# Where TensorE makes the output projection of a tile: ahead of the transposes of the convolution and ffn inputs, or behind them

## What was changed

In steps 2 to 7 of rounds 1 to 7, TensorE issues the six matmuls of `project` behind the transposes of `cz` into TC and of `fz` into TF; before, it issued them ahead of both. Step 0, step 1 and round 8 stay. Nothing else changes: the same instructions, buffers and semaphores, 42 times in another order.

```diff
-                    if r.end(k) and k > 0:
+                    if r.end(k) and (k == 1 or (k > 1 and not r.layers)):
                         project()
                     dense = r.end_mm(k)
                     if r.ffn_first(k):
...
                         z_conv()
                     if r.ffn(k) and not r.ffn_first(k):
                         z_ffn()
+                    if r.end(k) and k > 1 and r.layers:
+                        project()
                     if dense and not r.ffn_first(k):
                         end_half(0, VC // 2 if r.last(k) else 0)
```

## The computation

```python
def reference(x, ...):
    h = tok(x, W, b)                               # 4 gathered rows of 1024 and a bias
    h = h + attn(layernorm(h), ...)
    return h + ffn(layernorm(h), ...)              # (1024 x 1024 + low rank)

def attn(x, ...):
    h = x @ Win.T + bin
    for layer in range(4):
        y = silu(layernorm(h) * l1w + l1b)
        h = h + sconv(y, ...) * scl                # scan over the sequence, per channel
        y = silu(layernorm(h) @ w1.T + b1_)
        h = h + y @ w2.T + b2_
    return layernorm(h) @ Wout.T + bout            # the output projection
```

## Baseline

| what | value |
|---|---|
| time, median of 3 | 1845.96 us (1844.88 to 1848.39) |
| the profiled execution | 1845.55 us, span 1843.7 us |
| PE busy | 1494.8 us (81%), 6669 matmuls |
| DVE busy | 1337.2 us (73%) |
| POOL busy | 933.4 us (51%) |
| ACT busy | 510.6 us (28%) |
| mean granted TensorE clock | 0.919 |

### One profiled run, no edit

How to read it: one execution, slowest core, us unless ns; L and a number is a source line. 1 busy time by engine, 2 the same in 40 slices (tenths; PEclk the granted TensorE clock), 3 DMA queues, 4 the chain that set the end, 5 groups by cost and what they waited for, 6 DMA issues and landing times.

```text
span 1843.7 us, 20277 instructions
## 1 busy us (share of the span) xinstructions
PE 1494.8 (81%) x6669; PEld 756.4 (41%) x6669; DVE 1337.2 (73%) x3209; ACT 510.6 (28%) x688; POOL 933.4 (51%) x975
## 2 busy tenths in 40 slices
PE   7720234383699989998999899989998999899999
PEld 4310111141345544544454445444544554455444
DVE  3722552286588988898888888888888888888543
ACT  3020011132233333333333333333333333322300
POOL 3467410455566656674666476556656665322100
PEclk9865567597699999999999999999999999999999
DMA  9987733585567747773868476757765776000011
GB/s 305 322 166 156 207 132 132 139 147 102 103 128 145 151 94 138 145 151 74 153 133 161 77 144 137 154 91 138 146 129 100 152 147 118 24 26 27 24 46 46
DMA packets 83793, 235.42 MB, mean 128 GB/s; under 512 B 8669, under 2 KB 20197, under 8 KB 82793
## 3 DMA queue, kind: packets, MB, share of 16 engines
q0 software_dynamic: 40576, 151.01, 46.7%
q1 hardware_dynamic: 34648, 78.92, 11.4%
q10 hardware_dynamic: 8464, 4.20, 0.8%
HBM read 196.35 MB, written 54.55 MB: 136 GB/s over the span
## 4 chain that ended last, share of the span: by engine, by line
DVE 30%; POOL 21%; PE 20%; issue 13%; DMA 12%; ACT 3%; DVEq 0%; POOLq 0%; another core or an unknown queue 0%; ACTq 0%; SPq 0%
DVE conv L1115 5%; POOL G L428 5%; DMA G<-comb,idx_sb 5%; PE TF L765 3%; DMA G<-tok_w 3%; POOL rs_c L394 3%; PE FW L619 3%; POOL rs_f L394 3%; DVE st_e L946 3%; DVE AR L1089 3%; DVE ezT L1102 3%; DMA out<-AR 2%; ACT ezT L589 2%; DVE st_c L946 2%; DVE AR L1097 2%
## 5 line engine op out<-in xcount | busy, mean ns | idle before, releaser
L428 POOL DMA_INDIRECT G<-comb,idx_sb x224 | 378.5, 1690 | 235.4 <-DMA comb<-tok_wt 68.7
L748 PE MATMUL FO<-we,ezT 128*128 128x512 f16 x1024 | 391.3, 382 | 0.0
L747 PE MATMUL FO<-we,ezT 128*128 128x512 f16 x1024 | 391.2, 382 | 0.0
L749 PE MATMUL FO<-we,ezT 128*128 128x512 f16 x1024 | 390.9, 382 | 0.0
L619 PE MATMUL TC<-ident,conv 128*128 128x128 f32 x512 | 81.5, 284 | 223.5 <-DVE conv L957 200.4
L765 PE MATMUL TF<-fg,w 128*128 128x512 f32 x512 | 242.0, 595 | 0.0
L540 ACT ACTIVATE conv<-TC,par 128x512 f32<-128x512 f32 x64 | 49.8, 778 | 612.1 <-PE TC L619 603.6
L1115 DVE TENSOR_TENSOR_SCAN conv<-sm,conv 128x512 f32<-128x512 f32 x128 | 171.8, 1382 | 16.5 <-POOL conv L451 16.4
L619 PEld LDWEIGHTS TC<-ident,conv 128*128 128x128 f32 x512 | 64.4, 145 | 271.0 <-DVE conv L957 148.4
L584 ACT ACTIVATE fg<-F1a,b1p,sm 128x512 f32<-128x512 f32 x128 | 99.4, 777 | 238.1 <-PE F1a L679 237.8
L749 PEld LDWEIGHTS FO<-we,ezT 128*128 128x128 f16 x1024 | 100.8, 98 | 122.7 <-issue 3.3
(11 more groups left out here) (216 smaller groups left out, 2713.2 us busy)
## 6 DMA issues: line engine op xcount, KB each, us to landing
comb<-tok_wt SPq DMA_DIRECT2D x4, 4100.0 KB
G<-tok_w SPq DMA_DIRECT2D x16, 1024.0 KB, 16.9
out<-AR SPq DMA_DIRECT2D x64, 256.0 KB, 4.2
out<-oh SPq DMA_DIRECT2D x64, 256.0 KB, 3.8
we<-ffn_wt SPq DMA_DIRECT2D x4, 1024.0 KB, 7.9
G<-comb,idx_sb POOLq DMA_INDIRECT x224, 7.6
w<-w1t SPq DMA_DIRECT2D x1, 1024.0 KB, 12.0
ptab<-fz ACTq DMA_DIRECT2D x4, 256.0 KB, 10.7
```

What stands on the lines that cost most here:

```text
L428: nc.gpsimd.indirect_dma_start(G[:, t % RING, :], None, comb, bass.IndirectOffsetOnAxis(ap=idx_sb[:, t, q:q + 1].bitcast(u32), axis=0), co ...
L747: mm(FO[:, o], zh, we[:, v, 0, o], start=v == 0, stop=False)
L748: mm(FO[:, o], zh, we[:, v, 1, o], start=False, stop=False)
L749: last = mm(FO[:, o], zl, we[:, v, 0, o], start=False, stop=v == VC - 1)
```

## Expected

The prediction took TensorE and VectorE as both nearly full, with the last-ending chain through VectorE (`fz`, `oh`, `end_sum`). 42 steps times 1.4 us make 59 us, less 4 for GpSimd: 1846 plus 55 is 1901 us, range 1880 to 1920.

## Timing with the edit

The edit cost 2.8% of the run time.

The changed kernel took 1894.31 us (median of 4, 1885.0 to 1901.79) against 1845.42 us before: slower, ratio 1.0278, interval 1.0249 to 1.0308, or 48.9 us. Its profiled execution took 1901.79 us, span 1900.0 us. The two spans differ by 56.3 us; 5.3 us of that lie ahead of the first `end_sum` (487.7 against 482.4 us), where no instruction was moved.

The account below looks back on a forecast made before the run.

Parts of the forecast that it names:

- The forecast of `end_sum` 1.4 us later in a regular step: VectorE's `end_sum` waits for the last moved product and starts at about 1104.2 instead of 1102.80, 1.4 us later.
- The forecast that the delay passes on to the transpose of the normalised tile and the next step: Behind `end_sum`, the 1.4 us delay passes on to `end_z`, TensorE's `z_end` and the next step.
- The forecast of about 1.1 us of idle TensorE ahead of the two transposes: With the products moved away, TensorE stands idle for about 1.1 us ahead of the TC and TF transposes.
- The forecast that the earlier silu shortens nothing: ScalarE's silu starts about 0.9 us earlier, but the scan waits behind `end_sum` on VectorE, so no time is gained.
- The term for GpSimd in step 2: In step 2 of a round the chain goes through GpSimd and may hide part of the delay: 4 us taken off.
- the sum, 55 us forecast: Whole kernel: 42 steps times 1.4 us make 59 us, less 4, so 55 us on top of 1846.
- The reverse case: Earlier silu and rotation save about 0.9 us in each of 42 steps, later `end_sum` hidden: 1808 us; chance of faster 0.04.

## Looking back

### Why the prediction was right, and which term was mis-sized

**The main cause.** Moved behind the transpose of the ffn input `fz`, the six projection products lie between that transpose and VectorE's `end_sum`, which reads them. Before, they ran while VectorE was still normalising and were ready when `end_sum` came. In a step 4 of the changed kernel `oh` starts at 1129.40 and `end_sum` at 1131.63, after an idle time of 1.49 us that ended with the last product; before, 0.14 us passed there. VectorE's new wait sums to 61.1 us in 41 waits, and the kernel lost 48.9 us. The kernel with the products one place earlier, between the two transposes, took 1842.98 us, ratio 1.0001 (0.9979 to 1.0023): the whole loss is the order of the products and the `fz` transpose.

**The forecast of `end_sum` 1.4 us later in a regular step** was right: the intervals of steps 3 to 6 grew by 1.36 us in six of seven rounds. The way there was the forecast one: in a step 4 `fz` ends, its transpose starts at 1129.64, the products run from 1130.13 to 1131.21 at 0.22 us each, and `end_sum` starts at 1131.63.

**The forecast that the delay passes on to the transpose of the normalised tile and the next step** was right. It is VectorE's chain that passes it on: with six of 24 dense products left out of the changed kernel, TensorE waited 1.52 us for the normalised tile and the kernel still took 1893.48 us.

**The forecast of about 1.1 us of idle TensorE ahead of the two transposes** was near: 0.18 and 0.76 us, or 0.94, in a step 4. It does not add to the cost, because the step has grown by VectorE's wait already and TensorE is still ahead of its next input: it stands idle in front of the transpose of the normalised tile as before (first before, then after, in a step 4).

```profile
1109.45 1.09 PE L619 MATMUL FW<-ident,AR 128*128 128x128 f32 x8 [0.16 <-DVE AR L1097]
```

```profile
1138.29 1.09 PE L619 MATMUL FW<-ident,AR 128*128 128x128 f32 x8 [0.22 <-DVE AR L1099]
```

TensorE's time isn't free in general: 1.3 us of extra products in the kernel before, at the place where the projection went, cost 0.91 us in the regular steps and 1.6% in all, though `end_sum` didn't wait.

**The forecast that the earlier silu shortens nothing** held: the silu of the convolution input came 0.9 us earlier (ScalarE's idle time before it fell from 7.10 to 6.20 us in a step 4), and the steps 3 to 6, each 1.36 us longer, show no gain from it. In the kernel with the products between the two transposes the silu is as early (6.20 us idle), and the time is that of before.

**The term for GpSimd in step 2**, 4 us taken off because the chain goes through GpSimd there, named the right engine. Its size was nearly right by luck, for it was not worked out from any row: 7 times 1.36 less the measured 4.7 us make 4.8 us, and it differs by round (0.00 to 0.98 us). How GpSimd gives time back was not forecast. In this step GpSimd's rotation stands behind a gather and keeps its place, so a later `end_sum` moves its two small operations for the tile's standard deviation out from under VectorE's scans. The timeline of such a step, before:

```profile
1062.52 1.84 POOL L452 TENSOR_TENSOR conv<-conv,sinT 128x512 f32<-128x512 f32 x1
...
1063.72 2.91 DVE L1115 TENSOR_TENSOR_SCAN conv<-sm,conv 128x512 f32<-128x512 f32 x2
1063.75 1.68 POOL L392 TENSOR_TENSOR ve_e<-mv_e,eps_t 128x1 f32<-128x1 f32 x1
1065.50 1.50 POOL L394 TENSOR_TENSOR rs_e<-ve_e,mhalf 128x1 f32<-128x1 f32 x1
...
1067.04 0.81 DVE L1097 TENSOR_SCALAR AR<-AR,mv_e,rs_e 128x1023 f32<-128x1023 f32 x1 [0.41 <-POOL rs_e L394]
```

and after:

```profile
1088.27 1.85 POOL L452 TENSOR_TENSOR conv<-conv,sinT 128x512 f32<-128x512 f32 x1
...
1090.34 0.19 POOL L392 TENSOR_TENSOR ve_e<-mv_e,eps_t 128x1 f32<-128x1 f32 x1 [0.22 <-DVE mv_e L954]
1090.61 0.57 POOL L394 TENSOR_TENSOR rs_e<-ve_e,mhalf 128x1 f32<-128x1 f32 x1
1090.77 2.45 DVE L1117 TENSOR_TENSOR_SCAN conv<-sm,conv 128x512 f32<-128x512 f32 x2
...
1093.14 0.81 DVE L1099 TENSOR_SCALAR AR<-AR,mv_e,rs_e 128x1023 f32<-128x1023 f32 x1
```

Before, the addition took 1.68 us and began together with the scans; after, it took 0.19 us and was done when they began, and the second operation, begun just ahead of them, took 0.57 us instead of 1.50. The scans themselves took 2.45 us instead of 2.91, and VectorE no longer waited for GpSimd (0.41 us before). The normalisation of the tile followed `end_sum` (1060.30 before, 1087.34 after) after 5.80 us instead of 6.74.

**What was mis-sized: the sum, 55 us forecast and 48.9 measured.** In the trace rounds 1 to 7 grew by 51.2 us; the profiled execution was the slowest of the four. The forecast took 1.4 us for each of 42 steps, less the 4 us of step 2. A regular step cost 1.36, which makes 57.1, and step 7 of a round less: the interval from step 6 to 7 grew by 6.8 us in seven rounds, 0.97 each, and the next two gave 0.5 back. The interval from step 1 to 2 grew by 1.26 in the ordinary rounds, and the regular intervals of round 7 by 1.25, which takes off another 1.0. Against that, two intervals from step 1 to 2, of 2.16 and 3.58 us, added 3.2 us over the 1.26 of the others, which no term of the forecast held. Both have TensorE at half clock for a part (granted clock 0.76 over 7 us in round 1, 0.67 over 5 us and 0.79 over 8 us in round 7).

**The reverse case**, that the earlier silu and rotation would take 0.9 us off every step and TensorE's dense half would hide the later `end_sum`, did not come. `end_sum` stands ahead of the scans in VectorE's list, so the time from the end of `fz` to the scans grew, and the changed kernel with six of the first dense half's 24 products left out, so with a shorter dense half behind the same late `end_sum`, took 1893.48 us and was no faster.

**What stays open.** Step 6 to 7 grew by 0.48 us in one round and 1.36 in another; why is not shown. That the half clock made the two long intervals from step 1 to 2 is read from the traces alone: no run takes it away.

### What to carry to other kernels

In a list that an engine works through in order, work whose inputs are ready can fill a wait for another engine; what matters is that it is done before its own reader comes to it. Here the same six products cost nothing ahead of the transpose of the convolution input or between the two transposes, and 1.36 us a step behind the second. Where two engines are nearly full, lay both chains to the point where they meet and take the later one: here TensorE's new 0.94 us of idle time and VectorE's new wait of 1.49 us cost 1.36 us a step together, and did not add. Work left out can make an idle time longer and so bring the granted clock down: here a kernel with 252 products less was 0.46% slower.

### What the runs showed of the hardware

**TensorE's clock after an idle time.** With six of 24 products of the first dense half left out of the kernel before, TensorE was idle for 2.17 to 2.39 us ahead of the transposes of the normalised tile in step 2 of four rounds. It then ran at half clock for a while (0.58 over 4.1 us, in which it was busy for 4.08 us), and each of these intervals grew by 1.47 to 1.67 us; after 0.98 to 1.54 us of idle time in the other three rounds the clock stayed full. The kernel with these 252 products less was 0.46% slower (1.0046, interval 1.002 to 1.0073). The idle time alone does not decide it: in step 1 of round 8 TensorE was idle for 2.14 us ahead of the eight transposes in the kernel before and ran them at full clock in 1.09 us, and for 2.13 us in the kernel with the products between the two transposes, where they took 1.97 us at half clock. In round 7 of the changed kernel the clock fell twice between `end_sum` of step 1 and of step 2, once behind 3.31 us idle (1625.52) and once where TensorE was idle for 1.79 and 0.60 us. The second place:

```profile
1641.79 0.66 PE L619 MATMUL TC<-ident,conv 128*128 128x128 f32 x4 [1.79 <-DVE conv L959]
1643.05 0.66 PE L619 MATMUL TF<-ident,fz 128*128 128x128 f32 x4 [0.60 <-DVE fz L959]
...
1644.25 0.63 PE L708 MATMUL FW<-woh,lzlA 128*128 128x512 f16 x1
1644.68 0.63 PE L706 MATMUL FW<-woh,lzhA 128*128 128x512 f16 x1
```

The products start 0.43 us apart instead of 0.22, and the whole interval, with both falls in it, grew by 3.58 us instead of 1.26. The clock's two levels are 1.2 and 2.4 GHz. The Trainium skill, in "TensorE: Matmul & The Clock Gate", section "What's actually happening", says that the throttled clock is the default and that activity releases it. The traces agree: the clock fell after idle time and was full again behind busy stretches (1.00 over 1075.00 to 1078.00, 0.98 over 1647.00 to 1650.00). The spacings of 0.43 and 0.22 us are those that the Trainium skill gives in "TensorE: Matmul & The Clock Gate", section "Wait — 56ns, not 53.3ns?": 426.7 and 215.7 ns for 512 columns.

**A small GpSimd operation beside VectorE's scans.** The same 128x1 addition took 1.68 us under the scans and 0.19 us ahead of them, and the 128x1 power behind it 1.50 and 0.57 us. The long addition also began 0.6 us before the end of the rotation ahead of it on GpSimd; the power did not overlap with another operation of GpSimd. The Trainium skill, in "GPSIMD Engine Reference", section "Key points", says that GpSimd shares its SBUF interfaces with VectorE and names contention with VectorE instructions that have two SBUF inputs, as the scans do in this kernel. The trace agrees in direction; no run here separates the operands from other causes.
